# Gated cross-attention with an expert layer on eight cores: ScalarE's copies in another order and in smaller pieces, and the norm's product on VectorE

**Profile.** One profiled execution on the slowest core, in us unless ns is written; L12 is line 12 of the kernel. 1 busy time (PEld: TensorE's weight loads), 2 busy tenths in 40 slices (PEclk: granted clock), 3 DMA queues, 4 the chain that ended last, 5 costly groups with the idle time before them and its releaser, 6 DMA issues.

```text
span 446.8 us, 7133 instructions; the slowest of 8 cores (440.0 to 446.8 us)
## 1 busy us (share of the span) xinstructions
PE 410.7 (92%) x3030; PEld 283.4 (63%) x3030; DVE 233.7 (52%) x415; ACT 161.4 (36%) x226; POOL 130.9 (29%) x124
## 2 busy tenths in 40 slices
PE   2789879999989598997999998999999999999997
PEld 2567554444346376775464654678888888888885
DVE  0484345597635835653363637786536335435414
ACT  1355114566562324114233543446314314313110
POOL 1239330014462934335145225312202202202201
PEclk9999969999999999999799999999999999999999
DMA  7941020002000000005100000603430331210002
GB/s 159 328 149 61 10 96 0 1 2 95 1 2 0 0 2 0 1 1 179 59 3 1 3 1 1 235 1 131 152 141 13 129 141 41 101 48 0 1 2 94
DMA packets 5600, 26.70 MB, mean 60 GB/s; under 512 B 896, under 2 KB 896, under 8 KB 3648
## 3 DMA queue, kind: packets, MB, share of 16 engines
q1 hardware_dynamic: 5328, 25.97, 17.3%
q0 software_dynamic: 240, 0.27, 0.2%
HBM read 25.19 MB, written 1.05 MB: 59 GB/s over the span
## 4 chain that ended last, share of the span: by engine, by line
PE 78%; DVE 6%; POOL 6%; ACT 4%; issue 3%; DMA 2%; SPq 0%; ACTq 0%; POOLq 0%; DVEq 0%
PE banks L51 45%; PE banks L1001 10%; PE banks L1009 7%; PE banks L1083 5%; PE banks L1096 5%; PE banks L1105 3%; DMA stage<-in_ctx 2%; DVE neg_max L692 2%; POOL prob L356 1%; ACT prob L498 1%; PE banks L1013 1%; POOL arena L302 1%; POOL prob L382 1%; DVE o_norm L715 1%; PE banks L1296 1%
## 5 line engine op out<-in xcount | busy, mean ns | idle before, releaser
L51 PE MATMUL banks<-oT,arena 128*128 128x512 f32 (+1 forms) x456 | 100.1, 378 | 0.1
L692 DVE TENSOR_REDUCE neg_max<-banks 128x1 f32<-128x512 f32 (+3 forms) x128 | 69.0, 585 | 46.0 <-PE banks L1013 30.8
L51 PEld LDWEIGHTS banks<-oT,arena 128*128 128x128 f32 x456 | 82.4, 188 | 16.4 <-issue 0.3
L498 ACT ACTIVATE prob<-banks 128x1024 f32<-128x1024 f32 (+3 forms) x64 | 54.2, 862 | 75.5 <-PE banks L1001 75.3
L1009 PE MATMUL banks<-qk 32*128 32x512 f32 (+2 forms) x384 | 60.8, 402 | 0.2
L417 POOL TENSOR_TENSOR xT<-prob,xT 128x1024 fp32r<-128x1024 f32 x9 | 21.7, 2408 | 123.9 <-ACT xT L628 123.9
L1001 PE MATMUL banks<-qk 32*128 32x512 f32 (+2 forms) x384 | 51.8, 400 | 6.6 <-ACT prob L498 4.0
L1001 PEld LDWEIGHTS banks<-qk 32*128 32x128 f32 x384 | 28.3, 187 | 41.6 <-ACT prob L498 20.7
L51 PE MATMUL banks<-arena,xT 128*128 128x512 f32 x216 | 50.3, 389 | 0.0
L51 PEld LDWEIGHTS banks<-arena,xT 128*128 128x128 f32 x216 | 40.5, 188 | 8.4
L51 PE MATMUL banks<-xT,arena 128*128 128x512 f32 (+1 forms) x180 | 43.3, 394 | 2.4 <-ACT v L432 1.1
(11 more groups left out here) (160 smaller groups left out, 534.5 us busy)
## 6 DMA issues: line engine op xcount, KB each, us to landing
stage<-in_experts SPq DMA_DIRECT2D x5, 1024.0 KB, 5.8
v<-in_experts SPq DMA_DIRECT2D x4, 1024.0 KB, 5.8
sums<-in_experts SPq DMA_DIRECT2D x5, 512.0 KB, 3.6
stage<-in_Wq SPq DMA_DIRECT2D x2, 1024.0 KB, 6.0
prob<-in_experts SPq DMA_DIRECT2D x4, 512.0 KB, 3.7
stage<-in_ctx SPq DMA_DIRECT2D x2, 512.0 KB, 6.9
prob<-in_W_k SPq DMA_DIRECT2D x2, 512.0 KB, 11.1
x_tok<-in_x SPq DMA_DIRECT2D x1, 1024.0 KB, 13.1
```

The costliest lines, as they stand in the source:

```text
L51: last = pe.matmul(out, stationary(a, k), moving(b, k), start=(n == 0), stop=(n == 3 * len(chunks) - 1))
L498: nc.scalar.activation(prob[:, k % 2, 2 * p:2 * p + 2, q0:], banks[:, 2 * p:2 * p + 2, at:at + T - q0], ACT.Exp, scale=(D2 if causal else ...
L692: nc.vector.tensor_reduce(neg_max_of[:, h:h + 1, t], bank[at][:, 0:(t + 1) * P if causal else T], AX_X, ALU.max, negate=True).then_inc(s.m ...
```

**Timings so far.**

| quantity | value |
|---|---|
| runs before | 447.62, 448.22 and 494.12 us, median 448.22 |
| profiled execution | 448.47 us |
| its span on the slowest core (core 0) | 446.8 us |
| spans of the cores | 440.0 to 446.8 us |
| busy share of the span | TensorE 92%, VectorE 52%, ScalarE 36%, GpSimd 29% |
| mean granted TensorE clock, core 0 | 0.985 |

**Task.**

```
x = x + tanh(g_xattn) * cross_attention(layernorm(x), ctx)   # stage a: 16 heads of 32, keys from ctx
x = x + tanh(g_ffn)   * ffn(layernorm(x))

ffn(z):  z = z + attention(rmsnorm(z, w_ln1), Wq, Wkva, Wkvb, Wo)   # stage b: causal, latent keys/values, rope
         y = rmsnorm(z, w_ln2)
         return z + shared_expert(y) + sum over the top 2 of 8 experts (softmax weights) of expert(y)
```

**Change tried.** Four edits, all on the scalar, vector and GpSimd programs:

1. **Stage a's start.** ScalarE copies group 2's queries ahead of the small gate copy and of value 2, where before it copied them behind both.
2. **bq in pieces.** Each half of the stage b query weights is copied in two pieces of 128 x 1024, behind the exponentials of key tiles 2 and 3 of groups 2 and 3, where before it was one copy of 128 x 2048 behind those of key tile 1. GpSimd waits per piece.
3. **wo in pieces.** The stage b output weights are copied in four pieces of 128 x 512, one behind each key tile's exponentials of group 1 of stage b, where before it was one copy of 128 x 2048 behind key tile 1 of group 0.
4. **The norm's product.** The product (x - mean) * rstd between the stages moves from GpSimd to VectorE; the power stays on GpSimd. On VectorE tile 0's product stands ahead of `first_norm(1)`, tile 1's ahead of `first_norm(2)` and tiles 2 and 3 behind `first_norm(3)`.

```diff
--- before.py
+++ after.py
@@ -334,9 +334,9 @@
             nc.gpsimd.tensor_tensor(b_kvb[:, 1], kvb_raw, b_kvb[:, 0].bitcast(F32), ALU.subtract).then_inc(kv_rest, 1)
 
         def bq_rest_of(m):
-            pool.wait_ge(bq_main, m + 1)
             src = bq_raw[m].rearrange("p (k c) -> p k c", k=2)
             for k in range(2):
+                pool.wait_ge(bq_main, 2 * m + k + 1)
                 nc.gpsimd.tensor_tensor(b_wq[:, 1, 2 * m + k], src[:, k], b_wq[:, 0, 2 * m + k].bitcast(F32),
                                         ALU.subtract).then_inc(bq_rest, 1)
 
@@ -352,9 +352,6 @@
             pool.wait_ge(ms_ready, t + 1)
             nc.gpsimd.tensor_tensor(stat[:, 5, t:t + 1], stat[:, 3, t:t + 1], mhalf[:, t:t + 1],
                                     ALU.pow).then_inc(rms_ready, 1)
-            pool.wait_ge(rms_ready, t + 1)
-            nc.gpsimd.tensor_scalar(xn[:, t], x_tok[:, t], mv[:, t, 0:1], stat[:, 5, t:t + 1],
-                                    ALU.subtract, ALU.mult).then_inc(h_ready, 1)
         pool.wait_ge(var_ready, 1)
         nc.gpsimd.tensor_tensor(stat[:, 1], stat[:, 0], mhalf[:], ALU.pow).then_inc(b_rstd_ready, 1)
 
@@ -384,7 +381,7 @@
 
         def wo_rest_of(n):
 
-            pool.wait_ge(wo_main, 1)
+            pool.wait_ge(wo_main, n + 1)
             nc.gpsimd.tensor_tensor(b_wo[:, 1, n], wo_raw[:, n], b_wo[:, 0, n].bitcast(F32),
                                     ALU.subtract).then_inc(wo_rest, 1)
 
@@ -481,11 +478,12 @@
         act.wait_ge(wp_in, 16)
         nc.scalar.activation(a_wp[:, 0], wp_raw, ACT.Copy).then_inc(wp_main, 1)
         act.wait_ge(wv_rest, 1)
-        for t in range(TT - 1):
-            v_copy(a, A_BANK, t)
+        v_copy(a, A_BANK, 0)
+        v_copy(a, A_BANK, 1)
+        q_main_of(a, A_BANK, 2)
         act.wait_ge(gate_in, 16)
         nc.scalar.activation(wgate[:, 0], gate_raw[:], ACT.Copy).then_inc(wgate_main, 1)
-        q_main_of(a, A_BANK, 2)
+        v_copy(a, A_BANK, 2)
         def exps(s, g, k, causal):
 
             q0 = key_tile(g, k, causal) * P if causal else 0
@@ -507,6 +505,12 @@
                 elif k == 0 and g == 0 and not causal:
                     v_copy(s, A_BANK, TT - 1)
 
+        def bq_main_of(m, k):
+
+            act.wait_ge(raw_in[m + 1], 16)
+            nc.scalar.activation(b_wq[:, 0, 2 * m + k], bq_raw[m][:, k * 2 * C:(k + 1) * 2 * C],
+                                 ACT.Copy).then_inc(bq_main, 1)
+
         def take(s, g, part):
 
             if part == 0:
@@ -530,11 +534,8 @@
                     act.wait_ge(raw_in[0], 16)
                     nc.scalar.activation(b_kva[:, 0], kva_raw, ACT.Copy).then_inc(kv_main, 1)
                     nc.scalar.activation(b_kvb[:, 0], kvb_raw, ACT.Copy).then_inc(kv_main, 1)
-                if k == 1 and g >= 2:
-
-                    act.wait_ge(raw_in[g - 1], 16)
-                    nc.scalar.activation(b_wq[:, 0, 2 * g - 4:2 * g - 2],
-                                         bq_raw[g - 2].rearrange("p (k c) -> p k c", k=2), ACT.Copy).then_inc(bq_main, 1)
+                if g >= 2 and k >= 2:
+                    bq_main_of(g - 2, k - 2)
         last_mains(a)
 
 
@@ -583,9 +584,9 @@
                     rope_main_of(G - 1 + k)
                 if k == (1 if g == G - 1 else 3) and g:
                     output_main(b, g - 1)
-                if k == 1 and g == 0:
+                if g == 1:
                     act.wait_ge(wo_in, 16)
-                    nc.scalar.activation(b_wo[:, 0], wo_raw, ACT.Copy).then_inc(wo_main, 1)
+                    nc.scalar.activation(b_wo[:, 0, k], wo_raw[:, k], ACT.Copy).then_inc(wo_main, 1)
                 if k == 1 and g == 2:
                     gu_main_of(0)
 
@@ -774,6 +775,12 @@
             nc.vector.tensor_scalar(stat[:, 3, t:t + 1], mv[:, t, 1:2], 1.0 + EPS, EPS * EPS, ALU.mult,
                                     ALU.add).then_inc(ms_ready, 1)
 
+        def normed(t):
+
+            dve.wait_ge(rms_ready, t + 1)
+            nc.vector.tensor_scalar(xn[:, t], x_tok[:, t], mv[:, t, 0:1], stat[:, 5, t:t + 1],
+                                    ALU.subtract, ALU.mult).then_inc(h_ready, 1)
+
         last_reciprocal(a, 0)
         last_reciprocal(a, 1)
         last_rest(a, 0)
@@ -783,10 +790,14 @@
         first_norm(0)
         last_rest(a, 2)
         last_reciprocal(a, 3)
+        normed(0)
         first_norm(1)
         last_rest(a, 3)
+        normed(1)
         first_norm(2)
         first_norm(3)
+        normed(2)
+        normed(3)
         nc.vector.tensor_scalar(stat[:, 0], mv[:, :, 1], EPS, None, ALU.add).then_inc(var_ready, 1)
 
         def scaled_rests(dst, banks_of, w, main, rest, t):
```

**Outcome.** The kernel now needs 2.7% less time.

The changed kernel takes 435.51 us (median of 4 runs, 435.13 to 479.45), the kernel before 447.92 us on the same chip. The ratio is 0.973, with a 95% interval of 0.970 to 0.976. The forecast was 435.4. Some executions run at a lower granted clock throughout and take some 8 to 11% longer, as the one of 479.45 us did; without them the two medians are 435.36 and 447.62 us, and all times, ratios and intervals of the experiments leave them out.

The account below looks back on a forecast made before the run. TensorE, busy 92% of the span, was taken as the bound, gains coming from its idle time or clock. 7.3 + 1.7 + 0 + 4.1 - 0.1 = 13.0 us off 448.47 gave 435.5, put at 435.4; range 432.5 to 440.7.

Parts of the forecast that it names:

- Queries ahead of value 2: Stage a's start: the earlier query copy removes TensorE's idle time and the clock's fall, 4.4 + 1.9 + 1.0 = 7.3 us.
- The third term: Stage a's start: 1.0 us of clock gained in the 2.49 us between the transpose and group 3's projection.
- bq in pieces: Last group of stage a: exponentials of key tile 2 start at 129.85 instead of 131.58, gaining 1.7 us.
- cover for the second: Second bq piece, ready near 135.8: GpSimd is wanted for the norm's first power at 143.2 at the earliest, 7 us.
- The norm: Between the stages: VectorE replaces GpSimd as the bound, its rests end at 159.3 as before, gain 0.
- wo: Stage b, group 0: without the copy 1.78 us of idle time and 2.35 us of clock fall go, 4.1 us.
- The cost of 0.1 us in group 1: Stage b, group 1: the first wo piece makes an exponential 0.1 to 0.2 us late, put at 0.1 us.
- Core 0 would stay the slowest: Whole kernel: core 0 would go from 446.8 to 433.8 us, core 5 from 440.0 to 429.7.
- The clock falls elsewhere in the norm: Rival, chance 0.17: longer TensorE gaps in the norm make the clock fall there, costing 3 to 4 us, 439 us.
- a new fall behind the norm: Sign of a wrong forecast: the clock would newly fall behind the norm in the profile after; no size given.
- Doesn't do what it seems: Rival, chance 0.08: the clock falls at stage a's start and stage b's group 0 regardless; only 7.8 us go, 440.7.
- The norm pays after all: Rival, chance 0.12: in the norm products take 0.45 us and powers hide, 1.1 us more gain, 434.3 us.

Follow-up runs that it names:

- The fills: 18 useless TensorE products in the 4.4 us gap before stage a's first transpose of maxima: on the kernel before 447.12 us, on it with edits 2 to 4 439.67 us.
- the whole copy: The kernel before with bq still copied whole, but behind key tile 3 of groups 2 and 3 instead of key tile 1: 447.69 us, ratio 0.9994.
- the run with edits 2 to 4 and a fill: The kernel before with edits 2 to 4 and 18 useless products in the gap before the first transpose of maxima: 439.67 us, ratio 0.9810.
- the kernel with the fill: The kernel before with only 18 useless TensorE products added in the gap before the first transpose of maxima: 447.12 us, ratio 0.9989.

**Why the prediction was right, and where it was not.**

- **The bounds.** All four places were read rightly: each stretch of the first table moved where the forecast had it, and none that it did not name moved by over 0.1 us.
- **Queries ahead of value 2: 7.3 us forecast, 6.8 measured.** The idle time (4.4) and the projection (1.9) came as forecast. The third term, 1.0 us of clock between the transpose and the projection, was mis-sized and is 0.45: 2.04 us of the 2.49 remain at the full clock.
- **That the clock's part belongs to the gap.** This was an inference from two slices. The fills showed it: same place, same start of the transpose, 0.33 us of idle time instead of 4.41, and no fall.
- **bq in pieces: 1.7 forecast, 1.8 measured.** The sum had the fit of the first piece to within a tenth. It gave as cover for the second only the powers at 143. VectorE's last subtractions of stage a come 4.8 us ahead of the first power (131.58 against 136.37), and a rest that came later, as it does with the whole copy, would have run into them. This step of the reasoning was missing, and the forecast held by 0.2 us, which was luck.
- **The norm: 0 forecast, 0.4 gained.** The failed term is one that was left out, the small subtraction over four tiles, 0.54 us beside a GpSimd product and 0.16 us alone. The rest of the sum, products and waits together 2.9 us, is what the trace has (2.91), though split otherwise: a product takes about 0.5 us from start to start, not 0.55, and the waits are longer (0.46 and 0.44 us of idle time instead of 0.4 and 0.3). The rests start 9.76 us after the last reciprocal (146.17 - 136.41), and by the forecast 10.1 (155.0 - 144.9, where it stood on core 0), and 0.38 of that is the small subtraction. The power of tile 3 took 0.78 us beside tile 2's product instead of 0.55, on all eight cores, and VectorE waited for it. The Trainium skill, "SBUF — State Buffer", section "Who interferes with whom", says that a VectorE tensor_scalar can take the ports that it shares with GpSimd as an exclusive lock. By that rule the power would be held to the product's end at 145.20, 0.38 us. The 0.23 us seen fit the rule in direction, but don't show it.
- **wo: 4.1 forecast, 3.94 measured on the slowest core.** The cost of 0.1 us in group 1 was not there. Of the gap's 1.78 us some 0.5 was the load of wo landing late, since the gap is 1.26 and 1.29 us on the cores where ScalarE did not wait for it; moving the copy removed that as well. What the other cores gained was less: 1.0 us on those whose load was early and whose clock had held before. That they are not the metric is why the forecast had to be made on core 0.
- **Core 0 would stay the slowest: wrong.** After the change B, C and D agree on all cores to 0.1 us, and the slowest is simply the one that starts stage a last, here core 5.
- **Where luck helped.** The two larger misses cancel, 0.5 us too much for the queries and 0.4 too little for the norm. The slowest core of either profiled execution started stage a at the same time to 0.1 us, which no term of the sum secured. And the medians moved by 12.4 us, not 13.0; the 435.4 was reached from a profiled execution that was 0.55 us above the later median of the kernel before. So the forecast's meeting the measured time to 0.1 us says less than the stretches do.
- **The rivals.** "The clock falls elsewhere in the norm" did happen, on cores 2, 4, 5 and 7, where the clock over the norm was 0.89. It cost nothing as VectorE was late anyway: C is 14.03 us on all eight. The prediction named a new fall behind the norm as a sign of being wrong; this one ended within it, before the projection (1.66 or 1.67 us for the first twelve half products on each core). "Doesn't do what it seems" (440.7) is what a clock without a link to the gap would have given, and the projection of 3.0 us and the run with edits 2 to 4 and a fill speak against it. "The norm pays after all" had 0.4 of its 1.1 us and the wrong cause, as products took 0.55 us, not 0.45.

What stays open is why one core's clock falls behind a gap and another's does not behind the same gap. On cores 1 and 5 of the kernel with edit 1 alone the transpose began at 52.53 and at 52.49 us, and only core 5 lost 1.5 us in B. At the wo copy a gap of 1.78 us was followed by 11.45 us on core 0 before, and one of 1.82 us by 9.10 us on core 5 of the kernel with the fill. The Trainium skill, "TensorE: Matmul & The Clock Gate", "Part 1: The HAM clock gate", says that the chip's watch over TensorE runs free of the kernel, so that the same program meets it in different phases. No run here shows that phase; the spread over the cores would fit such a watch.

**What to carry to other kernels.**

A stall of TensorE of 1 to 4 us was priced twice in this kernel, by its length and by the fall of the clock that may follow it. Of the second part 0.5 us reached the time while other stalls of that size stood, and 2.4 us once they were closed, so look at all of them together, and on every core. Before copies are moved to where their own engine is free, follow the work that they release: here the rest on GpSimd and its collision with VectorE decided between 1.7 us and nothing, while for wo the size of the pieces did not matter at all.

**What the runs showed of the hardware.**

- Useless products in a 4.4 us gap kept TensorE at 2.4 GHz on eight cores of eight, in two kernels. Without them twelve products behind it took 4.1 to 5.1 us on the cores of the kernel before, instead of 3.0.
- GpSimd subtractions of 128 x 1024 (2.4 us) hold up VectorE subtractions with both inputs in SBUF to their own end: 3.26 us for two that take 0.28 us each.
- One load of 1 MB (wo) took 4.8 to 6.6 us from issue to landing on different cores of one execution, which made TensorE's gap behind it 1.3 to 3.1 us long.
- A 128 x 4 tensor_scalar of VectorE took 0.54 us beside a GpSimd tensor_scalar of 128 x 512 and 0.16 us without. It did not wait for the end of that instruction (151.44 + 2.08), so this is another effect than the one before, and its cause is open.
